# Digit-major one-hot blocks, a search by maximum, and a shared layer in 64 pieces

## The edit

The search's candidates come from a constant table of digits, with a fourth candidate that is the threshold itself; the step keeps the candidates whose total is high enough by one compare-multiply and takes the maximum. The loops of the search and of the shared layer are unrolled. The shared layer is cut into 64 pieces (one hidden product, or the four output products of one tile): three ahead of each search total, eight before the offset products, four before the transposes of the slots, seven after. Both one-hot blocks hold the digit as the outer dimension, the upper one is compared in fp16 and multiplied by the token numbers in one instruction afterwards, and the list product is one matmul of 13 by 16 for each tile and expert, 256 for each group of eight experts where there were 64. The second group's upper blocks are written before the first group's product is read, its lower blocks after.

```diff
@@ -62,9 +64,9 @@
 RING = 4
 EG = 8
 NT = TG * EC
-EH = EG // 2
-PH = 64
-PK = PH + EH * SA
+ET = 4
+PT = 128 // ET
+PK = PT * (ET - 1) + SA
 MID = T // 2
...
@@ -187,20 +190,20 @@
...
-        slot, slot_a, slot_bi = (sb(n, [T2, 2, NT * EG], I32) for n in ("slot", "slot_a", "slot_bi"))
-        slot_b = sb("slot_b", [T2, 2, NT * EG], F16)
-        hot_a = [sb(f"hot_a{g}", [T2, NT * EG, SA], F16) for g in range(2)]
+        slot = sb("slot", [T2, 2, NT * EG], I32)
+        part = sb("part", [T2, 2, 2, NT * EG], I32)
+        digit_ab = sb("digit_ab", [T2, 2, 2, NT * EG], F16)
+        hot_a = [sb(f"hot_a{g}", [T2, SA, NT * EG], F16) for g in range(2)]
         hot_b = [sb(f"hot_b{g}", [T2, SB_, NT * EG], F16) for g in range(2)]
...
@@ -606,14 +609,11 @@
                         act.wait_ge(out_sent[p], 16 * ((g - p) // 2) if isinstance(g, int) else 8 * (g - p))
                     nc.scalar.copy(out_g[p][:], bank[5 + 2 * p][0:T2, :].rearrange("p (u c) -> p u c", u=TG)).then_inc(shy_taken, 1)
 
-                for g in range(2):
-                    gelu_shared(g, g, True)
-                    take_shared(g, g, True)
-                with act.Fori(1, NG // 2) as j:
-                    for p in range(2):
-                        gelu_shared(2 * j + p, p)
-                        take_shared(2 * j + p, p)
+                gelu_shared(0, 0, True)
+                for g in range(NG):
+                    if g + 1 < NG:
+                        gelu_shared(g + 1, (g + 1) % 2, g == 0)
+                    take_shared(g, g % 2, g < 2)
 
                 def copy_tt(e, p):
                     act.wait_ge(tt_ready, e + 1)
...
@@ -912,47 +912,25 @@
                 dve.wait_ge(pr_ready, 1)
                 nc.vector.tensor_copy(prob_j[:].rearrange("p j (c e) -> p c j e", e=E),
                                       rows[:, :, D:ROW].rearrange("p (c j) e -> p c j e", j=TG)).then_inc(pr_ready, 1)
-                nc.vector.memset(thr[:], 0)
-                for k in range(1, 4):
-                    nc.vector.memset(digit[:, 0, k - 1:k], k << 28)
-                    nc.vector.memset(digit[:, 1, k - 1:k], (k ^ (k - 1)) << 28)
+                then(nc.vector.memset(thr[:], 0.0))
+                nc.vector.memset(cnt[:, 0:1], float(-(-CAP // EC)))
                 dve.wait_ge(xp_ready, 1)
                 then(nc.vector.tensor_copy(xp[:], bank[4][:, 0:GT]))
-                n_steps = m[0]
-                SEARCH = 7
-                def search(q, base):
-                    nc.vector.tensor_tensor(cand[:], thr[:].to_broadcast([128, 3]), digit[:, 0, :], ALU.bitwise_or).then_inc(step, 1)
-                    dve.wait_ge(step, base + 1)
+                def search(q):
+                    then(nc.vector.tensor_tensor(cand[:], thr[:].bitcast(I32).to_broadcast([128, 4]), digits[:, q, :], ALU.bitwise_or))
                     for k, hits in enumerate((above, equal, sel)):
-                        ins = nc.vector.tensor_scalar(hits[:], xp[:], cand[:, k:k + 1].bitcast(F32), None, ALU.is_ge, ALU.add, accum_out=cnt[:, k:k + 1])
+                        ins = nc.vector.tensor_scalar(hits[:], xp[:], cand[:, k + 1:k + 2].bitcast(F32), None, ALU.is_ge, ALU.add, accum_out=cnt[:, k + 1:k + 2])
                     ins.then_inc(cnt_ready, 1)
                     dve.wait_ge(tot_ready, q + 1)
-                    nc.vector.tensor_scalar(mask[:], bank[6][:, 0:3], CAP - 0.5, -1.0, ALU.is_ge, ALU.mult).then_inc(step, 1)
-                    dve.wait_ge(step, base + 2)
-                    nc.vector.tensor_tensor(flip[:], mask[:], digit[:, 1, :], ALU.bitwise_and).then_inc(step, 1)
-                    dve.wait_ge(step, base + 3)
-                    nc.vector.tensor_tensor(thr[:], thr[:], flip[:, 0:1], ALU.bitwise_xor).then_inc(step, 1)
-                    nc.vector.tensor_tensor(flip[:, 1:2], flip[:, 1:2], flip[:, 2:3], ALU.bitwise_xor).then_inc(step, 1)
-                    nc.vector.tensor_scalar(digit[:], digit[:], 2, None, ALU.logical_shift_right).then_inc(step, 1)
-                    dve.wait_ge(step, base + 5)
-                    nc.vector.tensor_tensor(thr[:], thr[:], flip[:, 1:2], ALU.bitwise_xor).then_inc(step, 1)
-                    dve.wait_ge(step, base + 7)
-                for q in range(2):
-                    search(q, n_steps + SEARCH * q)
-                with dve.Fori(1, NG - 1) as g:
-                    for q in range(2):
-                        search(2 * g + q, n_steps + SEARCH * (2 * g + q))
-                search(2 * NG - 2, n_steps + SEARCH * (2 * NG - 2))
-                m[0] += SEARCH * (2 * NG - 1)
-                t_f = thr[:].bitcast(F32)
+                    then(nc.vector.scalar_tensor_tensor(out=kept[:], in0=bank[6][:, 0:4], scalar=CAP - 0.5, in1=cand[:].bitcast(F32), op0=ALU.is_ge, op1=ALU.mult))
+                    then(nc.vector.tensor_reduce(thr[:], kept[:], AX.X, ALU.max))
+                for q in range(STEPS):
+                    search(q)
+                t_f = thr[:]
                 nc.vector.memset(run[:, 0:1], 0.0)
                 nc.vector.tensor_scalar(above[:], xp[:], t_f, None, ALU.is_gt, ALU.add, accum_out=col[:, 0:1])
                 nc.vector.tensor_scalar(equal[:], xp[:], t_f, None, ALU.is_equal, ALU.add, accum_out=col[:, 1:2]).then_inc(col_ready, 1)
...
@@ -973,27 +951,34 @@
                     nc.vector.tensor_scalar(slot[:, g, :].rearrange("p (n e) -> p n e", e=EG),
                                             bank[4][0:T2, :].rearrange("p (n e) -> p n e", e=E)[:, :, g * EG:(g + 1) * EG], 255.0, None, ALU.add).then_inc(slots_split, 1)
                     dve.wait_ge(slots_split, 4 * g + 1)
-                    nc.vector.tensor_scalar(slot_bi[:, g, :], slot[:, g, :], SB_ - 1, None, ALU.bitwise_and).then_inc(slots_split, 1)
-                    nc.vector.tensor_scalar(slot_a[:, g, :], slot[:, g, :], 4, None, ALU.logical_shift_right).then_inc(slots_split, 1)
+                    nc.vector.tensor_scalar(part[:, g, 0, :], slot[:, g, :], 4, None, ALU.logical_shift_right).then_inc(slots_split, 1)
+                    nc.vector.tensor_scalar(part[:, g, 1, :], slot[:, g, :], SB_ - 1, None, ALU.bitwise_and).then_inc(slots_split, 1)
                     dve.wait_ge(slots_split, 4 * g + 3)
-                    nc.vector.tensor_copy(slot_b[:, g, :], slot_bi[:, g, :]).then_inc(slots_split, 1)
+                    nc.vector.tensor_copy(digit_ab[:, g], part[:, g]).then_inc(slots_split, 1)
                     dve.wait_ge(slots_split, 4 * g + 4)
-                def hot_slots(g):
+                def hot_upper(g):
+                    for a in range(SA):
+                        ins = nc.vector.tensor_scalar(hot_a[g][:, a, :], digit_ab[:, g, 0, :], float(a), None, ALU.is_equal)
+                    ins.then_inc(hot_step, 1)
+                def hot_lower(g):
                     for b in range(SB_):
-                        nc.vector.tensor_scalar(hot_b[g][:, b, :], slot_b[:, g, :], float(b), None, ALU.is_equal)
-                    for a in range(SA):
-                        ins = nc.vector.scalar_tensor_tensor(out=hot_a[g][:, :, a], in0=slot_a[:, g, :], scalar=float(a), in1=id_row[:],
-                                                             op0=ALU.is_equal, op1=ALU.mult)
-                    ins.then_inc(hot_ready, 1)
+                        nc.vector.tensor_scalar(hot_b[g][:, b, :], digit_ab[:, g, 1, :], float(b), None, ALU.is_equal)
+                def hot_numbers(g):
+                    dve.wait_ge(hot_step, g + 1)
+                    nc.vector.tensor_tensor(hot_a[g][:], hot_a[g][:], id_row[:].unsqueeze(1).to_broadcast([T2, SA, NT * EG]), ALU.mult).then_inc(hot_ready, 1)
                 def own_lists(g):
                     dve.wait_ge(prod_ready, g + 1)
-                    nc.vector.tensor_tensor(own[g][:].rearrange("k (h e) b -> k h e b", h=2),
-                                            bank[5 + 2 * g][0:PK, 0:EH * SB_].rearrange("k (b e) -> k e b", e=EH).unsqueeze(1).to_broadcast([PK, 2, EH, SB_]),
-                                            diag[:].rearrange("k (h e) b -> k h e b", h=2), ALU.mult).then_inc(own_ready, 1)
+                    nc.vector.tensor_tensor(own[g][:].rearrange("k (q t) b -> k q t b", t=ET),
+                                            bank[5 + 2 * g][0:PK, 0:EG // ET * SB_].rearrange("k (q b) -> k q b", b=SB_).unsqueeze(2).to_broadcast([PK, EG // ET, ET, SB_]),
+                                            diag[:].rearrange("k (q t) b -> k q t b", t=ET), ALU.mult).then_inc(own_ready, 1)
                 def token_numbers(g):
...
@@ -1007,11 +992,15 @@
                 dve.wait_ge(slot_taken, 1)
                 split_slots(0)
-                hot_slots(0)
+                hot_upper(0)
+                hot_lower(0)
+                hot_numbers(0)
                 split_slots(1)
+                hot_upper(1)
                 own_lists(0)
+                hot_lower(1)
                 token_numbers(0)
-                hot_slots(1)
```

(96 more changed lines are left out.)

## What the kernel has to compute

```python
h = _L0_tok_ref(x, ...)
h = h + _L0_attn_ref(_layernorm(h), ...)
xf = _layernorm(h).reshape(T, 128)                  # T = 3136
probs = softmax(xf @ gate_w)                        # 16 experts
scores, tok_idx = jax.lax.top_k(probs.T, 196)       # a list of 196 tokens for each expert
hid = gelu(einsum('ecd,edh->ech', xf[tok_idx], w1) + b1[:, None, :])
y = (einsum('ech,ehd->ecd', hid, w2) + b2[:, None, :]) * scores[..., None]
routed = zeros_like(xf).at[tok_idx.reshape(-1)].add(y.reshape(-1, 128))
shared = gelu(xf @ sw1 + sb1) @ sw2 + sb2
return h + routed + shared
```

## Baseline

| | us |
|---|---|
| median of 3 runs | 852.41 (850.35 to 856.59) |
| the profiled execution: time / span | 851.06 / 849.1 |
| TensorE busy, VectorE busy (whole span) | 710.5, 491.8 |
| stretch 632 to 692 us (search, shared layer): TensorE / VectorE busy | 55.52 / 42.74 |
| stretch 692 to 714 us (slots, one-hot blocks): TensorE / VectorE busy | 0.98 / 20.65 |
| stretch 714 to 735 us: TensorE / VectorE / GpSimd busy | 6.62 / 18.54 / 12.81 |
| stretch 752 to 800 us (experts): TensorE / VectorE / GpSimd busy | 31.74 / 7.32 / 38.10 |

### One profiled run, no edit

One profiled execution on the slowest core, in us unless ns is written; L12 is line 12 of the kernel. 1 busy time (PEld: TensorE's weight loads), 2 busy tenths in 40 slices (PEclk: granted clock), 3 DMA queues, 4 the chain that ended last, 5 costly groups with the idle time before them and its releaser, 6 DMA issues.

```text
span 849.1 us, 21567 instructions
## 1 busy us (share of the span) xinstructions
PE 710.5 (84%) x7110; PEld 588.3 (69%) x7110; DVE 491.8 (58%) x1930; ACT 360.9 (43%) x1103; POOL 269.8 (32%) x457
## 2 busy tenths in 40 slices
PE   5899999999999999999999678999559951477662
PEld 5878888888888888888888456666437751466562
DVE  6576666666666766666666636565457778621110
ACT  0355555555555555555555346555233320123220
POOL 2132323232323232322222101232311110567874
PEclk9899999999999999999999798879559995589986
DMA  8411010101010101010100000000024110056541
GB/s 220 110 27 33 17 32 16 32 16 32 16 32 16 32 16 32 16 31 20 28 22 17 1 2 3 3 3 3 2 66 148 28 30 0 22 108 143 118 83 17
DMA packets 45195, 33.79 MB, mean 40 GB/s; under 512 B 23605, under 2 KB 39410, under 8 KB 45152
## 3 DMA queue, kind: packets, MB, share of 16 engines
q1 hardware_dynamic: 40032, 29.78, 13.2%
q0 software_dynamic: 5120, 3.42, 3.0%
HBM read 28.16 MB, written 5.02 MB: 39 GB/s over the span
## 4 chain that ended last, share of the span: by engine, by line
PE 71%; DVE 11%; POOL 6%; issue 4%; ACT 3%; DMA 3%; SPq 1%; POOLq 0%; DVEq 0%
PE psum L1117 16%; PE psum L1093 12%; PE psum L1108 8%; PE psum L1124 5%; PE psum L1133 5%; PE psum L1393 4%; POOL out_dram L426 4%; DVE hot_a L987 3%; PE psum L1080 3%; PE psum L1386 3%; PE psum L1066 2%; POOL tok L418 2%; DMA idx_b<-in_idx_dram 2%; PE psum L1294 1%; PE psum L1318 1%
## 5 line engine op out<-in xcount | busy, mean ns | idle before, releaser
L370 POOL TENSOR_SCALAR probs<-probs,p_rec 118x196 f32<-118x196 f32 (+1 forms) x320 | 134.1, 433 | 324.6 <-DVE p_rec L735 322.0
L452 ACT ACTIVATE probs<-probs,neg_max 118x196 f32<-118x196 f32 (+1 forms) x320 | 143.5, 449 | 82.9 <-DVE neg_max L711 82.9
L1117 PE MATMUL psum<-p_t,x_n 98*97 98x294 f32 x512 | 141.6, 419 | 2.8 <-issue 1.2
L1093 PE MATMUL psum<-x_t,g_t 97*118 97x196 f32 (+1 forms) x640 | 123.1, 332 | 0.0
L721 DVE COPY p_t<-psum 98x472 f32<-98x472 f32 (+1 forms) x192 | 102.4, 561 | 29.8 <-PE psum L1108 27.8
L711 DVE CUSTOM_DVE_ANT_0 probs<-psum,bias_neg 118x196 f32<-118x196 f32 (+1 forms) x320 | 100.0, 358 | 33.8 <-PE psum L1093 32.5
L1117 PEld LDWEIGHTS psum<-p_t,x_n 98*97 98x97 f32 x512 | 81.9, 165 | 43.4 <-issue 10.3
L1093 PEld LDWEIGHTS psum<-x_t,g_t 97*118 97x118 f32 (+1 forms) x640 | 102.4, 183 | 0.0
L1108 PE MATMUL psum<-ident,probs 118*98 118x118 f32 (+1 forms) x640 | 87.2, 266 | 9.0 <-DVE p_t L721 8.6
L464 ACT COPY px_t<-psum 97x294 f32<-97x294 f32 x128 | 52.2, 408 | 79.8 <-PE psum L1117 75.5
L1108 PEld LDWEIGHTS psum<-ident,probs 118*98 118x98 f32 (+1 forms) x640 | 68.2, 127 | 22.3 <-issue 10.0
(11 more groups left out here) (211 smaller groups left out, 1060.3 us busy)
## 6 DMA issues: line engine op xcount, KB each, us to landing
w<-in_w_dram SPq DMA_DIRECT2D x32, 256.0 KB
x_t<-in_x_t_dram SPq DMA_DIRECT2D x32, 147.0 KB, 2.2
x_n<-in_x_dram SPq DMA_DIRECT2D x32, 147.0 KB
idx_b<-in_idx_dram SPq DMA_DIRECT2D x7, 525.2 KB
prob_rows<-rows SPq DMA_DIRECT2D x1, 1764.0 KB
out_dram<-out_g SPq DMA_DIRECT2D x8, 196.0 KB
x_s<-in_x_s_dram SPq DMA_DIRECT2D x32, 36.8 KB, 1.7
b<-in_b_dram SPq DMA_DIRECT2D x16, 49.0 KB
```

What stands on the lines that cost most here:

```text
L370: ins = nc.gpsimd.tensor_scalar(probs[0:m, kp, c, :], probs[0:m, kp, c, :], p_rec[0:m, kp, c:c + 1], 0.0, ALU.mult, ALU.add)
L452: nc.scalar.activation(probs[0:m, kp, c, :], probs[0:m, kp, c, :], ACT.Exp, bias=neg_max[0:m, kp, c:c + 1], scale=-1.0, accum_out=p_sum[0: ...
L1093: ins = nc.tensor.matmul(s_bank[c // 2][0:m, (c % 2) * N:(c % 2 + 1) * N], g_t[:, b, c * CR:c * CR + m], x_t[p][:, b * N:(b + 1) * N], sta ...
L1117: ins = nc.tensor.matmul(banks[a][0:CA, 0:6 * NQ], x_n[p][:, 2 * b + s, :], p_t[:, s, a * 6 * NQ:(a + 1) * 6 * NQ], start=(s == 0), stop=( ...
```

## Expected

TensorE's program order was taken to bound the kernel from 632 to 692 us, then VectorE. The sum -8.5 (search) - 9 (blocks) + 3.6 (products) + 0.8 (order) + about 0.6 = -12.5 gave 840 us, range 832 to 849.

## On the chip

The kernel now needs 2.5% less time.

| | before | after |
|---|---|---|
| median, us | 852.91 (850.35 to 856.59) | 831.33 (830.87 to 832.84) |
| ratio | | 0.9747 (0.9708 to 0.9785) |
| the profiled execution: time / span | 851.06 / 849.1 | 831.37 / 829.6 |

A forecast was written before the change was run, and what follows sets the result against it.

The forecast's parts named there:

- In the search TensorE's order of work is the bound, afterwards VectorE's chain: Search, 632 to 692 us: TensorE's program order bounds it before, two steps per 7.25 us turn; VectorE's 2.9 us chain after.
- Fifteen steps of 2.9 us end near 676 us, eight pieces hold the offset products until 683, 8.5 us saved: Search and offset products: fifteen steps take 44 us, eight pieces 6.4 us; end about 683 against 691.4 before.
- The upper blocks cost 5.3 us instead of 14.5, 9 us saved: First group's thirteen hot_a blocks: 1.8 us digit-major plus 3.5 for the fp16 multiply; a wider conversion saves 0.3.
- 256 small products at 21 ns cost 3.6 us more, VectorE's order 0.8, 4.4 us lost: First group's lists: products take 5.5 us instead of 1.92; hot_lower(1) ahead of token_numbers(0) adds 0.8.
- About 0.6 us more: Last term of the sum, given without working; the second group's dearer product and its gained 5.3 us wait were named before.
- From the first scatter on only earlier: End of the kernel: GpSimd's indirect DMAs run the same queue, merely earlier; claimed from the first gather on.
- The way to the slower side: List products: strided weights and columns cost 60 ns each, 15 us a product, +13 in both groups, about 861; slower 0.08.

## Looking back

### Why the prediction was right in its direction and wrong in its size

The forecast was 12.5 us less and 840 us, the measurement 21.6 us less and 831.33. The main cause of the measured gain is two chains cut short, each worth about 10 us and shown alone. With the digit-major blocks alone the kernel took 842.3 us, and with the new search and its schedule alone 842.7, against 852.5 before. In the traces the way from the transposes of the probabilities to the slots fell from 65.1 to 54.9 us, and the writing of the first group's blocks from 17.6 to 7.2.

- **"In the search TensorE's order of work is the bound, afterwards VectorE's chain": right.** With the new arithmetic under the old order the kernel kept its time (ratio 1.00) and the old turns of 7.25 us for two steps. With the old arithmetic under the new order a step took 3.24 us instead of 2.78, and the way to the slots took 63.4. Only together did they bring it to 54.9. The margin is thin: over fifteen steps TensorE waited 5.5 us in all for VectorE's counts.
- **"Fifteen steps of 2.9 us end near 676 us, eight pieces hold the offset products until 683, 8.5 us saved": mis-sized, 10.3 us were saved.** The search did end at 675.8 us. Its step took 2.78 us and not 2.9, but TensorE's first three pieces took 3.90 us where 2.4 had been put, and that took back more than half of it. The search had started 0.6 us later than before the change, and the eight pieces then took 6.1 us instead of the 7 between 676 and 683. That VectorE would wait for these pieces was foreseen: it waited 3.6 us.
- **"The upper blocks cost 5.3 us instead of 14.5, 9 us saved": mis-sized, in the multiply.** 3328 fp16 columns were put at one column a cycle, 3.5 us; they took 1.89. The stage lost 10.5 us. The Trainium skill, page "VectorE: DVE Perf Modes", section "Mode 2×_1P — pack two bf16 into one 32-bit read", says that an operation of two 16-bit tensors can do two elements a cycle; by that, an estimate of 1.7 us and a fixed part, and the trace agrees.
- **"256 small products at 21 ns cost 3.6 us more, VectorE's order 0.8, 4.4 us lost": the sum nearly right (4.6 us), and by luck.** The 0.8 us came out: from reading the product to the first gather it took 4.5 us instead of 3.7. The other 3.8 us are not the product's. It took 5.1 us instead of 1.9, with 12 ns for each of its matmuls (3.03 us for 254) and a gap of 1.8 us in it. But VectorE reached it a microsecond after its end, because two integer splits ahead of it took 1.74 and 1.88 us beside GpSimd's adds. With the digit-major blocks alone, where no adds ran beside them, the splits took 0.30 us each, VectorE waited for the product, and the first gather came 1.1 us sooner after the blocks.
- **"About 0.6 us more": the step that failed most.** The forecast gave this last term of its sum no working, and what is left for it is the stage between the first gather and the first scatter. That stage took 4.1 us less. The prediction named two terms for it, 3.6 us more for the second product and its 5.3 us wait gained, whose balance is 1.7 less, and put +0.6 in the sum. Measured, the second product took 5.1 us instead of 1.9, the wait of 5.3 us was gone, and the first gather landed 4.7 us after its start instead of 6.5, which was not foreseen. With 14.6 us of added VectorE work ahead of the second group's multiply the stage went from 22.6 to 30.9 us and the time to 838.9; with the same work placed behind the multiply the time was 832.1. So the wait is what counts, not a busy VectorE as such. In three kernels with the old lists the stage took 25.3 to 26.7 us, so 4.1 may be up to 1.4 too much, and the sign stays.
- **"From the first scatter on only earlier": right**, 102.5 and 102.6 us.

In the profiled spans the misses are 1.8 us of the search, 1.5 of the blocks and 4.7 between gather and scatter, less 1.0 of smaller terms (a later start of 0.6 among them): 12.5 becomes 19.5. The other 2.1 us are, but for 0.2, that the profiled execution of before lay 1.9 us under its median. Where they lie is not shown; two other kernels with the old order of the shared layer took 1.5 us longer on the way to the slots.

The way to the slower side, 60 ns a product and 861 us, did not come about: with strided weights and strided columns a product took 12 to 15 ns, a quarter of that. The 861 us also left out the wait of 5.3 us that the second group gains in any case; with it the same prices give about 856.

### What to carry to other kernels

Where two engines alternate in a loop, cut the work of the one that is ahead into pieces that fit the other's chain and shorten that chain in the same change: here the new arithmetic alone brought nothing, the new schedule alone 1.7 to 3.2 us, and both 10.3. Write one-hot blocks with the digit outermost and all operands in fp16, and bring in the weights by one multiply over the whole block (3.7 us instead of 14.5). When a sum has a cost and a gain in the same stage, write both down in it, and look at what runs on VectorE in the first microseconds of an indirect DMA or of a GpSimd operation.

### What the runs showed of the hardware that was not expected

**Gaps in a burst of short matmuls.** The list products are cut at places 128 matmuls apart: the first product after 126 and 254 where VectorE was made to read it before turning to the second group, the second after 111 and 239 where VectorE's work was added ahead of the second group's multiply. The changed kernel shows the later cut of each, after 254 and 239. TensorE then waits 1.0 to 2.0 us with the mark "issue". With one weight load for each matmul, 128 of them are 256 instructions. The DMA view of the changed kernel for 696 to 699 us, around its first gap, has one packet of the instruction queue:
```profile
q8 instruction: 1, 0.02, 2.9%
```
The three kernels have eight such gaps, and with each goes one such packet, which starts 0.4 to 1.4 us ahead of it; beside the list products of the kernel before there is none. The Trainium skill, page "Runtime: NRT & Kernel Launch", section "Instruction fetch mechanics", says that instructions are refilled in 16 KiB blocks, 256 of them; the trace agrees, with gaps 256 instructions apart. The page calls this cost mostly hidden; if the gaps are this cost, at 12 ns a matmul it is not. That the fetch is the cause was argued from these numbers and not tried. The kernel before had 64 longer products in each group (30 ns each) and no such gap.

**VectorE and GpSimd hold each other up, both ways.** GpSimd's residual add takes 1.27 us during the search, and two of them took 7.94 beside the one-hot blocks and the splits. VectorE's integer splits take 0.30 us each with GpSimd idle and 1.74 and 1.88 beside the adds. The first indirect gather always had VectorE at work beside it: its issue took 1.87 us beside the end of the fp16 multiply (changed kernel), 2.93 beside sixteen fp16 comparisons and the first compare-multiplies (before), and 5.81 beside 29 comparisons and the fp16 multiply, where it ended 1.05 us after the multiply did. Later gathers with VectorE idle took 0.97 us; in the kernel before, beside the old blocks' compare-multiplies, four of the seven took 1.71 to 1.76. The Trainium skill, page "SBUF — State Buffer", section "SBUF: two separate sides", says that VectorE in its two-port modes and GpSimd take turns at a shared pair of ports, each for a whole instruction, and that a DMA of GpSimd's queue stalls because its descriptors can't be written meanwhile. The traces agree that each holds up the other, and here a row of short VectorE instructions, the longest 1.88 us, kept one gather back to its end; that the ports are the reason was not tried.
